# A two-block conditioned transformer on one core: the first norms with buffers of their own and an earlier place in VectorE's queue, second copies of buffers, and a ring of four tiles for the heads' rows

**Profile.** The page is one execution under the profiler, slowest core; times in us unless marked ns, Lnnn a source line. Parts: engine busy times, 40 slices in busy tenths (PEclk is TensorE's granted clock), DMA queues, the critical chain, the costliest instruction groups (busy, mean ns, idle before and its releaser), DMA issues.

```text
span 178.8 us, 5496 instructions
## 1 busy us (share of the span) xinstructions
PE 162.6 (91%) x2222; PEld 122.3 (68%) x2222; DVE 145.8 (82%) x409; ACT 99.1 (55%) x206; POOL 101.3 (57%) x155
## 2 busy tenths in 40 slices
PE   7999979999998999999799999998876979896993
PEld 2566538858874887876698698887645837664772
DVE  5644270589999999999989999999899999999511
ACT  3154646479869555884559766599614515251220
POOL 4310110247097669949975994699399598481100
PEclk9999987999999999999999999999999999999999
DMA  5981364999994000000000000000000000000110
GB/s 136 247 283 25 106 207 142 220 310 261 250 235 112 4 4 2 4 0 0 4 0 4 20 0 21 1 5 17 0 4 0 0 0 4 0 2 4 33 33 17
DMA packets 8475, 12.14 MB, mean 68 GB/s; under 512 B 1538, under 2 KB 7170, under 8 KB 8450
## 3 DMA queue, kind: packets, MB, share of 16 engines
q1 hardware_dynamic: 8196, 11.73, 25.1%
q10 hardware_dynamic: 254, 0.07, 0.2%
HBM read 10.98 MB, written 0.81 MB: 66 GB/s over the span
## 4 chain that ended last, share of the span: by engine, by line
PE 49%; DVE 28%; ACT 12%; issue 5%; DMA 3%; SPq 2%; ACTq 0%; DVEq 0%
PE banks L1391 16%; PE banks L1403 7%; PE banks L1322 5%; DVE bank_d L830 5%; DVE bank_d L748 4%; PE banks L1424 3%; DVE s L807 3%; PE banks L1412 3%; DVE pa L281 3%; PE banks L1294 2%; SPq L295 2%; DVE xm L755 2%; PE banks L1256 2%; PE banks L1375 2%; PE banks L1269 2%
## 5 line engine op out<-in xcount | busy, mean ns | idle before, releaser
L391 POOL TENSOR_TENSOR rstd<-ve,mhalf 128x1 f32<-128x1 f32 x32 | 18.1, 569 | 50.9 <-DVE ve L739 50.8
L281 POOL TENSOR_TENSOR pa<-P,QKV 128x288 f32<-128x288 f32 x44 | 37.3, 875 | 13.6 <-ACT P L570 13.6
L273 POOL TENSOR_TENSOR pq<-QKV 128x288 f32<-128x288 f32 x56 | 43.5, 810 | 2.0 <-ACT QKV L566 2.0
L1391 PE MATMUL banks<-xmT,w1m 128*128 128x128 f32 (+1 forms) x160 | 33.3, 290 | 0.5 <-ACT xmT L514 0.3
L1391 PE MATMUL banks<-xmT,rest 128*128 128x128 f32 (+1 forms) x160 | 31.3, 278 | 0.0
L1391 PEld LDWEIGHTS banks<-xmT,w1m 128*128 128x128 f32 (+1 forms) x160 | 23.3, 185 | 5.9 <-ACT xmT L514 2.1
L514 ACT ACTIVATE xmT<-banks 128x256 f32<-128x256 f32 x32 | 12.1, 380 | 23.1 <-PE banks L1294 23.0
L1403 PE MATMUL banks<-w,hT 128*128 128x144 f32 (+1 forms) x160 | 23.3, 294 | 1.4 <-ACT hT L562 1.1
L1391 PEld LDWEIGHTS banks<-xmT,rest 128*128 128x128 f32 (+1 forms) x160 | 23.9, 185 | 0.0
L762 DVE TENSOR_TENSOR banks<-banks,MOD 128x144 f32<-128x144 f32 x32 | 9.9, 311 | 16.9 <-PE banks L1403 13.2
L1403 PEld LDWEIGHTS banks<-w,hT 128*128 128x128 f32 (+1 forms) x160 | 20.4, 190 | 4.0 <-ACT hT L562 1.8
(11 more groups left out here) (94 smaller groups left out, 301.3 us busy)
## 6 DMA issues: line engine op xcount, KB each, us to landing
MOD<-kept SPq DMA_DIRECT2D x16, 216.0 KB, 5.2
MOD<-kept SPq DMA_DIRECT2D x16, 108.0 KB, 4.1
MOD<-kept SPq DMA_DIRECT2D x24, 54.0 KB, 3.8
wa<-in_wa SPq DMA_DIRECT2D x4, 270.0 KB, 5.5
w<-in_dn SPq DMA_DIRECT2D x2, 360.0 KB, 6.4
w1m<-in_up SPq DMA_DIRECT2D x2, 288.0 KB, 5.8
out<-X SPq DMA_DIRECT2D x8, 72.0 KB, 1.6
X<-in_x SPq DMA_DIRECT2D x1, 432.0 KB, 6.8
```

What stands on the lines that cost most here:

```text
L273: return engine.tensor_tensor(pq[:, hs], q.unsqueeze(2).broadcast_to([P, n, H, HD]), k.unsqueeze(1).broadcast_to([P, n, H, HD]), ALU.mult)
L281: return engine.tensor_tensor(pa[:, hs], p.unsqueeze(2).broadcast_to([P, n, HD, H]), v.unsqueeze(1).broadcast_to([P, n, HD, H]), ALU.mult)
L391: nc.gpsimd.tensor_tensor(of(rstd[i], t)[:], of(ve[i], t)[:], mhalf[:], ALU.pow).then_inc(S[f"rstd{i}"], 1)
L1391: last = mm(dst, w1[i][k][:, m * P:m * P + cols], of(xmT[xi], t)[:, k, :], start=k == 0, stop=k == KC - 1)
```

**Timings so far.**

| | before |
|---|---|
| median of 3 runs | 184.99 us (182.81 to 187.39) |
| the profiled execution's own time | 180.65 us |
| its span in the profile | 178.8 us |
| PE busy | 162.6 us (91%) |
| DVE busy | 145.8 us (82%) |
| POOL busy | 101.3 us (57%) |
| ACT busy | 99.1 us (55%) |
| matmuls on `warm`, whose results are not used | 46, 12.4 us |

**Reference program.**

```python
mod = silu(c) @ Wa + ba                       # six vectors of 144 for each sequence
sh_a, sc_a, g_a, sh_m, sc_m, g_m = split(mod, 6)
x = x + g_a * attn(ln(x) * (1 + sc_a) + sh_a)
x = x + g_m * mlp(ln(x) * (1 + sc_m) + sh_m)
# block 0: causal attention among the 32 rows of a sequence (16 heads of 9), MLP with silu
# block 1: attention among the 16 heads of one row (scores 16 x 16 for each row), MLP with gelu
```

**Patch.**

- `COPIES`, empty before, gives two copies to most buffers that pass from one engine to another, and eight (`TILES`) to the buffers of the stage-0 norm.
- In stage 0 `centre` writes into the tile's own `xm` buffer in SBUF, and `modulate` works in it in place. In the other stages both use the PSUM region `u[i]` as before.
- `QKV` and `P1` hold four tiles, not eight.
- The order of the calls on TensorE, VectorE, ScalarE and GpSimd is another, and so are the PSUM banks (`HOME`) and a part of the waits that only hold an engine back. The order of SyncE's transfers is the same. The matmuls on `warm` are 20 fewer: 18 of them in the last part of the queue, from just ahead of `hidden(7, 0)`, and two ahead of `hidden(1, 0)`.

```diff
+HELD = 4
-COPIES = {}
+COPIES = {"qT": 2, "Kx": 2, "s0": 2, "p0": 2, "pT": 2, "ctx0": 2, "ctxT": 2, "xm0": TILES, "xm1": 2, "xm3": 2, "xmT0": 2, "xmT2": 2, "xmT3": 2, "hT0": 2, "e1": 2, "mv1": 2, "ve1": 2, "st1": 2, "mv2": 2, "ve2": 2, "st2": 2, "mv3": 2, "ve3": 2, "st3": 2, "st0": TILES, "mv0": TILES, "ve0": TILES, "rstd0": TILES}
-        QKV = sb("QKV", [P, TILES, 3 * D])
-        P1 = sb("P1", [P, TILES, H * H])
+        QKV = sb("QKV", [P, HELD, 3 * D])
+        P1 = sb("P1", [P, HELD, H * H])
...
+            def centred(t, i):
+
+                return u[i] if i else of(xm[0], t)[:, 0:D]
...
-                nc.vector.scalar_tensor_tensor(u[i], tile(X, t), of(mv[i], t)[:, 0:1], mod(t, 3 * i + 1), ALU.subtract, ALU.mult
+                nc.vector.scalar_tensor_tensor(centred(t, i), tile(X, t), of(mv[i], t)[:, 0:1], mod(t, 3 * i + 1), ALU.subtract, ALU.mult
...
-                nc.vector.scalar_tensor_tensor(of(xm[i], t)[:, 0:D], u[i], of(rstd[i], t)[:], mod(t, 3 * i), ALU.mult, ALU.add
+                nc.vector.scalar_tensor_tensor(of(xm[i], t)[:, 0:D], centred(t, i), of(rstd[i], t)[:], mod(t, 3 * i), ALU.mult, ALU.add
```

VectorE's queue around the start of the stagger (the part that the prediction speaks of):

```diff
             statistics(2, 0)
             variance(2, 0)
-            dve.wait_ge(S["var0"], 3)
+            variance_eps(2, 0)
             statistics(3, 0)
+            variance(3, 0)
+            statistics(4, 0)
+            variance(4, 0)
+            statistics(5, 0)
             causal_sum_inverse(0)
+            variance(5, 0)
             causal_context(0)
-            variance_eps(2, 0)
+            variance_eps(3, 0)
+            dve.wait_ge(S["ve0"], 4)
+            variance_eps(4, 0)
+            dve.wait_ge(S["ve0"], 5)
+            variance_eps(5, 0)
+            statistics(6, 0)
             gate(0, 0)
             residual(0, 0)
             statistics(0, 1)
             variance(0, 1)
+            variance(6, 0)
             variance_eps(0, 1)
+            centre(0, 1)
+            variance_eps(6, 0)
             centre(2, 0)
-            centre(0, 1)
             modulate(0, 1)
             modulate(2, 0)
             causal_max(1)
-            dve.wait_ge(S["xm0"], 3)
-            variance(3, 0)
+            statistics(7, 0)
             causal_shift(1)
+            centre(3, 0)
+            dve.wait_ge(S["cen0"], 4)
+            centre(4, 0)
+            modulate(3, 0)
             gate(0, 1)
-            variance_eps(3, 0)
             residual(0, 1)
+            causal_sum_inverse(1)
             statistics(0, 2)
+            causal_context(1)
+            centre(5, 0)
+            variance(7, 0)
             variance(0, 2)
-            causal_sum_inverse(1)
+            dve.wait_ge(S["cen0"], 6)
+            centre(6, 0)
             variance_eps(0, 2)
-            causal_context(1)
             centre(0, 2)
+            modulate(4, 0)
             modulate(0, 2)
-            dve.wait_ge(S["xm2"], 1)
-            centre(3, 0)
-            modulate(3, 0)
-            statistics(4, 0)
             gate(1, 0)
```

More of the change, by code:

```diff
@@ L580, in _ @@
             copy_direct(1)
+            spread_values(0)
+            copy_queries(0)
             spread_keys(0)
[L582 to L583 removed]
             modulation(0)
@@ L587, in _ @@
             copy_probs(0)
+            spread_values(1)
+            copy_context(0)
             copy_queries(1)
-            copy_context(0)
             spread_keys(1)
-            spread_values(1)
-            modulation(1)
             copy_norm(0, 1)
             copy_norm(2, 0)
+            modulation(1)
             exp_causal(1)
@@ L622, in _ @@
             copy_probs(3)
-            copy_norm(2, 1)
+            exp_causal(4)
             silu_hidden(2)
+            copy_probs(4)
             copy_context(3)
+            spread_values(5)
+            copy_norm(6, 0)
             exp_heads(1)
[L627 to L630, removed]
+            copy_queries(5)
+            copy_context(4)
             copy_norm(2, 2)
             copy_norm(3, 1)
+            spread_keys(5)
@@ L674, in _ @@
[L674 to L678, removed]
+            copy_norm(5, 2)
+            copy_qkv(5)
+            exp_causal(7)
+            copy_probs(7)
+            copy_norm(6, 1)
+            silu_hidden(6)
+            copy_norm(2, 3)
+            copy_context(7)
+            exp_heads(5)
+            gelu_hidden(2)
             copy_norm(6, 2)
@@ L854, in _ @@
             statistics(1, 0)
+            variance(1, 0)
+            variance_eps(1, 0)
+            centre(1, 0)
             clear_values(1)
             nc.vector.memset(rest1[:], 0.0).then_inc(S["zeros1"], 1)
-            variance(1, 0)
-            centre(1, 0)
-            variance_eps(1, 0)
             modulate(1, 0)
@@ L901, in _ @@
             variance(1, 1)
-            variance_eps(4, 0)
             variance_eps(1, 1)
             centre(1, 1)
-            statistics(5, 0)
-            centre(4, 0)
+            variance_eps(7, 0)
+            centre(7, 0)
             modulate(1, 1)
-            score_products(0, 3)
             causal_max(2)
             causal_shift(2)
+            modulate(5, 0)
+            score_products(0, 3)
             score_products(0, 2)
+            sum_scores(0, 3)
+            sum_scores(0, 0)
+            modulate(6, 0)
+            sum_scores(0, 2)
             sum_scores(0, 1)
-            sum_scores(0, 2)
-            sum_scores(0, 0)
-            sum_scores(0, 3)
-            modulate(4, 0)
-            heads_max(0, 3)
+            causal_sum_inverse(2)
+            heads_max(0, 1)
+            causal_context(2)
             heads_shift(0)
             gate(1, 1)
-            causal_sum_inverse(2)
             residual(1, 1)
             statistics(1, 2)
-            causal_context(2)
             variance(1, 2)
-            value_products(0, 1)
-            value_products(0, 0)
             variance_eps(1, 2)
-            variance(5, 0)
-            heads_sum(0)
+            centre(1, 2)
             gate(2, 0)
-            centre(1, 2)
             residual(2, 0)
@@ L934, in _ @@
             statistics(2, 1)
-            sum_values(0, 0)
-            variance(2, 1)
-            variance_eps(5, 0)
-            heads_sum_inverse(0)
-            centre(5, 0)
-            centre(2, 1)
-            variance_eps(2, 1)
-            causal_max(3)
-            causal_shift(3)
-            sum_values(0, 2)
-            sum_values(0, 3)
-            modulate(2, 1)
-            sum_values(0, 1)
-            heads_context(0, 1)
-            sum_scores(1, 0)
-            heads_to_rows(0)
-            causal_max(4)
-            modulate(5, 0)
-            causal_shift(4)
-            causal_sum_inverse(3)
-            sum_scores(1, 1)
+            causal_max(3)
+            variance(2, 1)
+            heads_sum(0)
+            variance_eps(2, 1)
+            value_products(0, 1)
+            centre(2, 1)
+            value_products(0, 0)
+            causal_shift(3)
+            modulate(2, 1)
+            sum_values(0, 2)
+            sum_values(0, 1)
+            sum_values(0, 3)
+            causal_max(4)
+            heads_sum_inverse(0)
+            causal_shift(4)
+            sum_values(0, 0)
+            sum_scores(1, 2)
+            heads_context(0, 0)
+            causal_sum_inverse(3)
+            heads_to_rows(0)
             causal_context(3)
             sum_scores(1, 3)
-            sum_scores(1, 2)
-            heads_max(1, 2)
+            sum_scores(1, 1)
+            sum_scores(1, 0)
             features_to_rows(0)
-            heads_shift(1)
-            statistics(6, 0)
             gate(2, 1)
@@ L967, in _ @@
             statistics(2, 2)
-            variance(6, 0)
+            heads_max(1, 0)
+            variance(2, 2)
             statistics(3, 1)
-            variance(2, 2)
-            variance_eps(6, 0)
+            variance_eps(2, 2)
+            heads_shift(1)
+            variance(3, 1)
+            causal_sum_inverse(4)
+            variance_eps(3, 1)
+            centre(2, 2)
+            causal_context(4)
+            modulate(2, 2)
+            centre(3, 1)
+            heads_sum(1)
+            modulate(3, 1)
@@ L972, in _ @@
             gate(0, 2)
-            variance(3, 1)
-            variance_eps(2, 2)
+            value_products(1, 0)
             residual(0, 2)
-            centre(2, 2)
-            centre(3, 1)
-            variance_eps(3, 1)
+            sum_values(1, 2)
             statistics(0, 3)
-            modulate(2, 2)
+            gate(4, 0)
+            heads_sum_inverse(1)
+            sum_values(1, 1)
             variance(0, 3)
-            dve.wait_ge(S["xm2"], 3)
-            centre(6, 0)
+            residual(4, 0)
@@ L998, in _ @@
+            sum_scores(2, 2)
+            causal_max(5)
+            heads_to_rows(1)
+            causal_shift(5)
+            gate(3, 1)
+            features_to_rows(1)
+            residual(3, 1)
+            variance(4, 1)
+            sum_scores(2, 1)
             sum_scores(2, 0)
```

(334 more changed lines are left out.)

311 lines of the change are left out of this document (134 added, 177 removed), and 30 rows, old and new, of the table HOME.

**Forecast.** VectorE was taken to bound the kernel's middle, so only its idle time would move the end: -3.6 (moved work) + 4.5 (stall) + 0.8 (norms) - 2 (copies, order) = -0.3 us, giving 184.5 us, between 179.5 and 189.0.

**After the run.** Change in run time: +2.2%.

| | before | after |
|---|---|---|
| median of 20 runs | 183.86 us (180.03 to 187.61) | 187.05 us (183.44 to 191.18) |
| the profiled execution's own time | 180.65 us | 187.77 us |
| its span | 178.8 us | 185.9 us |
| PE busy | 162.6 us (91%) | 163.8 us (88%) |
| DVE busy | 145.8 us (82%) | 144.8 us (78%) |

The change makes the kernel slower: the ratio is 1.022, with a 95% interval of 1.015 to 1.029, so whether it is slower by more than 2% is not settled. It leaves out disturbed executions, so it is not just the quotient of the two medians.

The account below looks back on a forecast made before the run.

Parts of the forecast that it names:

- VectorE bounds the middle: Middle of the kernel: VectorE busy 19.27 us of the 20 from 60 us and 19.42 of the 20 from 100.
- the mechanism and the moment of the stall: centre(4, 0), ahead of tile 0's MLP gate in VectorE's in-order queue, waits for modulation landing at about 37 us.
- the stall was priced at 4.5 us: Gate of tile 0's MLP on VectorE: slips from 33.0 to about 37.5 us, +4.5 us.
- the gain that the stall hid: VectorE's idle time: -3.6 us from work moved ahead of the gate, -2 us in the middle, against +0.8 us.
- moved work: Before tile 0's MLP gate: statistics of tiles 4 to 7 and parts of norms 3 to 6 fill idle, -3.6 us.
- copies and the new order: Middle of the kernel: with held rows, they win back part of 0.6 to 0.7 us idle per 20 us, -2 us.
- the second step of the norm on two SBUF operands: Norms of eight tiles on VectorE: reading SBUF twice may cost up to 0.15 us more, taken as +0.8 us.
- the strongest way to slower: Whole kernel: stall passes whole to the end, new order wins nothing, about 189.5 us; slower by over 2% had chance 0.23.

**Why the prediction was wrong.**

The forecast was 184.5 us (179.5 to 189.0), which means no change, with 0.23 for slower by over 2%. The median of 187.05 us lies inside that range, but the kernel is slower beyond doubt (ratio 1.022, 1.015 to 1.029).

The main cause of the outcome: VectorE's queue now has centre(4, 0) ahead of the gate of tile 0's MLP, and its modulation lands only at 37 us. VectorE stands still for 11.1 us, and TensorE, starved for 6.1 us behind it, goes on at a granted clock of 0.50 from 40 to 45 us. With the four transfers issued eight places sooner, and nothing else altered, the kernel took 176.45 us, 10.6 us less; with the transfers left and the three centrings put behind that gate it took 178.16 us. The price of the placement is 9 to 11 us, and it hides a gain of 5 to 8 us (the two mended kernels had ratios of 0.971 and 0.963 to the kernel before, and medians 6.4 and 8.1 us under it).

Point by point:

- Right in part: that VectorE bounds the middle. Its work hardly changed (144.8 us against 145.8) and its idle time grew (41.1 against 33.0). But TensorE was as busy in the rows of before that this was read from (19.49 us of the 20 from 60 us and 20.00 of the 20 from 100 us, where VectorE had 19.27 and 19.42), and the forecast left TensorE out of its sum.
- Right: the mechanism and the moment of the stall. The prediction worked out a landing at about 37 us and the gate at about 37.5; they came at 37.04 and 37.61.
- Wrong, the step that failed: the stall was priced at 4.5 us, as the slip of the gate from 33.0 to 37.5. The trace gives such a slip (4.6 us), but the stall cost 9 to 11 us, for two reasons. First, 33.0 us was not the start that the change would otherwise have had: TensorE's matmuls for this gate end at 30.42 us in the change's own trace, and with the transfers sooner the gate began at 30.78 us, so the slip is 6.8 us. Where the granted clock was lower from 20 to 30 us, while the MLP ahead of the gate ran, both ends moved together: 33.47 us with the calls later (clock 0.85) against 40.85 us with the stall left and warm matmuls in the hole (clock 0.83), a slip of 7.4 us. The prediction had paired the gate of an execution with a low clock (0.83) with a landing that it worked out. Second, it looked at VectorE alone and gave TensorE's starvation no price. With 26 warm matmuls in the hole and the stall left as it was, the kernel took 182.54 us, so the lower clock, with what follows from it, is worth about 4.5 us of the 10.6, or by the ratios to before (1.022, 0.986, 0.963) 3.7 of 5.9 points. The rest, 4 to 6 us, goes with the late start.
- Right in kind, and rather too small: the gain that the stall hid. The prediction took 3.6 us for moved work and 2 us for copies and the new order, less 0.8 us, so 4.8 us in all. The moved work was well counted: ahead of this gate VectorE did 17.58 us of work with the transfers sooner, and 14.15 us in the kernel before. With the transfers sooner the profiled execution is 4.6 us shorter than that of before (174.2 against 178.8 us): VectorE does 3.9 us more of its work in the first 40 us (24.38 against 20.48 us) and 1.3 us more from 40 to 150 us (107.49 against 106.19 us). By medians it is 8.1 us (176.45 against 184.58 us), as the profiled execution of before was a quick one, and by the ratio of 0.963 it is 6.8 us. How much of the gain is order and how much are the banks was not taken apart; the copies alone, in the old order, won nothing (187.14 us, ratio 1.002 to 1.026).
- Too large: the second step of the norm on two SBUF operands. In the change's trace it took 390 ns, and 359 ns where it reads PSUM, so eight tiles cost 0.25 us and not 0.8. With the copies alone, in the order of before, it took 438 ns against 352 ns, 0.7 us over eight tiles. The term is also not what its own figures give: up to 0.15 us in each of eight tiles are up to 1.2 us. (The centring that the prediction took as 0.38 us is 0.36 us in the row that it names.)
- Half right: the strongest way to slower. It said that the stall would pass whole to the end and that the new order would win nothing, at 189.5 us, which is 184.99 us and the 4.5 us, with its own gain of 3.6 us left out. The stall did pass to the end, but the change also won 5 to 8 us. The price of the stall and the gain were both taken too small, and the two errors partly cancel: that the median of 187.05 us lies inside the range is luck.

**What to carry to other kernels.**

In an in-order queue, moving work forward is safe only as far as its last input has landed: compare the landing time in the trace with the new place of the call before filling an idle stretch, and move the transfer forward with the call. Price a stall for every engine behind it, not just for the one that waits: what TensorE loses in clock afterwards came to about half of the loss here. When a promising change is a little slower, look for one blocking wait before giving it up: here one moved line turned a loss of 2% into a gain of 4%.

**What the runs showed of the hardware.**

- The kernel before spreads widely from run to run, from 180.19 us at a mean granted clock of 0.999 to 189.42 us at 0.973 in thirteen runs, while four runs of the change with its transfers sooner stayed within 0.8 us (175.97 to 176.78 us, clock 0.977 to 0.980) on the same chip. Four runs of the change with its calls later spread over 3.5 us (177.33 to 180.87 us) at clocks just as close (0.979 to 0.981). The mean clock alone does not order the runs: the change took 185.69 us in one at 0.944 and 187.85 us in one at 0.972. What makes a kernel steady is not shown.
- Two traces (the change, and the copies alone) have a hole in TensorE's stream between 56 and 61 us, of 1.7 and 2.0 us, that the profile puts down to "issue", and in both the granted clock then falls to 0.50 and 0.51 from 60 to 65 us. The traces of before and of the four other kernels show no "issue" wait of TensorE over 0.5 us. The rows of after around it:

```profile
PE banks L1319 <- issue: 1.7, 1, 1.7
...
60.00:65.00 5.00, 5.00 (x37) 4.67 (x22) 4.59 (x12) 1.97 (x7) 2.93 (x3) 0.50 0.00 0
```

What makes these holes stays open. From 60 to 80 us, with this second fall of the clock in it, VectorE of the kernel after falls another 2.0 us behind the kernel before (17.29 against 19.27 us of work). The run that kept TensorE at work had no such hole, so its 4.5 us may hold a part that belongs to this one.
